# Wide-head attention: the softmax division moved to the probabilities, the attention output produced transposed

## The chip, the core and the metric

The kernel runs as one program on one core of a Trainium2 chip. The engines of the core are TensorE (matrix products and transposes, into PSUM), VectorE, ScalarE, GpSimd and SyncE (DMA). They run side by side, each through its own queue in order, and are held together by semaphores. The metric is the device time of one execution in microseconds; lower is better.

## The reference

Four layers, each an attention (or mixture of experts) on a context and a feed-forward part, act on 32 x 64 tokens of width 128. The change touches one of these parts, the wide-head attention of the second layer, with 16 heads of 64 dimensions:

```python
def _L1_xattn_ref(x, context, ln_gamma, ln_beta, w_q, w_kv, w_out, b_out, gate):
    xn = _layernorm(x, ln_gamma, ln_beta)
    q = (xn @ w_q).reshape(B, SQ, 16, 64)
    kv = context @ w_kv
    k, v = jnp.split(kv, 2, axis=-1)        # each reshaped to (B, SK, 16, 64)
    scores = jnp.einsum('bqhd,bkhd->bhqk', q * SCALE, k)
    attn = jax.nn.softmax(scores, axis=-1)
    out = jnp.einsum('bhqk,bkhd->bqhd', attn, v).reshape(B, SQ, 1024)
    out = out @ w_out + b_out
    return out * jnp.tanh(gate[0])

x = x + _L1_xattn_ref(_layernorm(x), ctx_1024, ...)
```

There are 64 queries and 64 keys per sequence, and everything is float32.

## The kernel before

`wide_head_attention` (L575 to L894) works on 16 tiles of 128 tokens, a tile being two sequences (index b). The heads go in pairs: c counts the eight pairs and u the head of a pair. A software pipeline of 21 steps brings tile n into step n; each engine runs the same loop (`pipeline`, L48) over its own list of stages, written out by hand in its `step` function, and a stage in step n works on tile n, n - 1 and so on down to n - 4. The first seven steps and the last ones are unrolled.

TensorE's list (L741 to L760) is: `scores` of tile n - 2 (L694), `turn_x` of n - 1 (L668), `turn_probs` of n - 3 (L705), `queries` of n - 1 (L680), `turn_out` of n - 4 (L731), `keys` of n (L643), `weigh_values` of n - 3 (L720), `project` of n - 4 (L738), `values` of n - 2 (L658). Each product in float32 appears in the trace as two passes, each with a load of its weights. Scores and weighing use the array as four quarters of 64 x 64, the values as two halves of 128 x 64, the others whole. Scores and weighing put the row half u into bank u of their PSUM pair and the sequence b onto the partitions 64 b to 64 b + 63.

ScalarE (L767 to L811) moves results from PSUM to SBUF: `xnT`, the turned probabilities `probT`, `qT`, the turned output `oT` (L798), `kT`, and then takes the exponential of the next probabilities (L811). VectorE (L837 to L888) makes the two layer norms, the maximum (L848) and the subtraction (L850) on the scores, the sum of the probabilities (L860), its reciprocal (L862), the multiplication of the weighted values by it (L867, from PSUM `pO` into `on`), the bias and the gated addition to X (L873, L875), and the copies of `v` (L888). GpSimd makes the two powers for the norms and a copy of the context.

PSUM has three pairs of banks here: `pS` for scores, `pP` shared by turned probabilities, turned output and projection, `pO` for weighted values; J0 and J1 are shared by queries, keys, values and `turn_x`. A tile is therefore turned, weighed and projected under waits that keep these banks apart (for example L700 to L703 and L725 to L729). The weights, among them `w_out` as `w["o"]` (L2427), are loaded by SyncE at the start of the program (L2565), and all engines wait once for all of these loads before the second part of the program.

## Time and profile before

| | us |
|---|---|
| median of 3 runs (lowest to highest) | 997.4 (996.21 to 999.2) |
| the profiled execution | 998.37 |
| its span | 996.5 |
| TensorE busy in the span | 783.5 (79%) |
| VectorE busy | 651.3 (65%) |
| ScalarE busy | 468.0 (47%) |
| GpSimd busy | 371.2 (37%) |
| stage of the changed function | 149.9 to 349 |

The mean granted clock of TensorE over the span was 0.875 of full speed. The span is the time from the first to the last instruction of the program; the time of an execution lies a little above it. The page cuts the span into 40 equal slices of 24.9 us, and gives for each the busy share of each engine, the granted clock and the DMA traffic; the stage of the changed function fills the slices 7 to 14. In all rows PE is TensorE's matmuls, PEld its weight loads, DVE VectorE, ACT ScalarE, POOL GpSimd; L and a number is the line of the kernel; a shape like 128*64 128x512 is the size of the array used and the operand that streams through it.

### The profile page before, as it was taken

What the parts mean: (1) busy time and instruction counts of PE and PEld (TensorE: products, weight loads), DVE (VectorE), ACT (ScalarE), POOL (GpSimd) and SP (SyncE); (2) the same over time, 40 slices, a digit from 0 to 9 for tenths busy, and PEclk for the clock granted to TensorE, in tenths of its full rate; (3) what the DMA queues carried; (4) which work ended last, traced back from release to release, by engine and by line L of the source; (5) the groups of instructions that cost most, each with busy time, mean ns of one, the idle gap of its engine ahead of it and who ended that gap; (6) DMA issues with size and microseconds to landing.
All of it is one profiled execution on the core that took longest, in us unless ns stands there. A gap on an engine that the chain in (4) does not pass through costs nothing.

```text
span 996.5 us, 24233 instructions
## 1 busy us (share of the span) xinstructions
PE 783.5 (79%) x8057; PEld 646.9 (65%) x8057; DVE 651.3 (65%) x1641; ACT 468.0 (47%) x948; POOL 371.2 (37%) x470
## 2 busy tenths in 40 slices
PE   6998889999999879998299983479893499849005
PEld 3776788888888668996298872379883266633005
DVE  3886765777777677776655336633334699967895
ACT  3786425544555244443066541046562166615753
POOL 5663602111110080110367772047773466310800
PEclk9999698999999969999699996569997599958557
DMA  6300000000000000004434224011214000000001
GB/s 190 97 0 1 1 1 2 2 3 1 0 0 2 1 1 22 20 18 144 125 95 115 76 48 114 21 30 52 53 52 108 1 3 0 1 0 0 0 0 43
DMA packets 49218, 36.06 MB, mean 36 GB/s; under 512 B 7665, under 2 KB 44978, under 8 KB 49138
## 3 DMA queue, kind: packets, MB, share of 16 engines
q1 hardware_dynamic: 43420, 24.45, 8.7%
q0 software_dynamic: 4992, 10.23, 3.8%
q8 instruction: 48, 0.79, 0.3%
q10 hardware_dynamic: 726, 0.33, 0.1%
q14 instruction: 32, 0.26, 0.1%
HBM read 26.73 MB, written 8.26 MB: 35 GB/s over the span
## 4 chain that ended last, share of the span: by engine, by line
PE 55%; DVE 18%; POOL 11%; issue 7%; ACT 4%; DMA 3%; DVEq 1%; ACTq 1%; SPq 0%; POOLq 0%
PE psum L1140 7%; POOL y_scratch L1903 5%; POOL E_rows L1895 5%; PE psum L738 3%; PE psum L680 3%; PE psum L643 3%; PE psum L1781 3%; PE psum L658 3%; PE psum L373 2%; PE psum L2078 2%; PE psum L347 2%; PE psum L317 2%; DVE X L1986 2%; PE psum L1109 2%; PE psum L1806 2%
## 5 line engine op out<-in xcount | busy, mean ns | idle before, releaser
L1781 PE MATMUL psum<-E_XT,E_weights 128*128 128x128 f32 x780 | 104.1, 282 | 1.5 <-DVE E_XT L1931 0.8
L1781 PEld LDWEIGHTS psum<-E_XT,E_weights 128*128 128x128 f32 x780 | 96.9, 198 | 2.9 <-DVE E_XT L1931 1.5
L1895 POOL DMA_INDIRECT E_rows<-rows_scratch,route_token_of x78 | 76.5, 981 | 58.0 <-DVE route_token_of L1614 29.9
L1903 POOL DMA_INDIRECT y_scratch<-E_y,route_place_of x78 | 77.9, 998 | 32.5 <-issue 20.7
L1397 DVE SCALAR_TENSOR_TENSOR X<-psum,E_gates,X 128x128 f32<-128x128 f32 x256 | 71.8, 344 | 26.3 <-PE psum L1140 25.9
L493 POOL TENSOR_TENSOR A_kexp<-A_kT,hmask 128x512 f32<-128x512 f32 x64 | 66.4, 1058 | 27.6 <-ACT A_kT L414 27.6
L1140 PEld LDWEIGHTS psum<-E_w,E_h 128*128 128x128 f32 x512 | 67.9, 194 | 11.4 <-ACT E_h L1226 5.9
L1226 ACT ACTIVATE E_h<-psum,cols 128x512 f32<-128x512 f32 x64 | 43.8, 687 | 61.5 <-PE psum L1111 61.5
L1140 PE MATMUL psum<-E_w,E_h 128*128 128x128 f32 x512 | 68.8, 278 | 4.6 <-ACT E_h L1226 3.9
L198 POOL TENSOR_TENSOR rstd<-vareps,nhalf 128x4 f32<-128x4 f32 x24 | 24.7, 1031 | 124.1 <-DVE vareps L192 124.1
L1862 ACT ACTIVATE E_h<-psum,cols 128x128 f32<-128x128 f32 x156 | 44.5, 368 | 55.4 <-PE psum L1781 55.4
L215 PE MATMUL psum<-ident,xn 128*128 128x128 f32 x80 | 21.5, 423 | 56.2 <-DVE xn L206 49.6
L1946 DVE TENSOR_TENSOR E_h<-E_sg,psum 128x384 f32<-128x384 f32 x39 | 21.6, 554 | 50.0 <-PE psum L1781 42.2
L215 PEld LDWEIGHTS psum<-ident,xn 128*128 128x128 f32 x80 | 14.6, 220 | 60.9 <-DVE xn L206 33.8
L1806 PE MATMUL psum<-L1w,E_h 128*128 x312 | 43.9, 284 | 7.5 <-issue 6.2
L461 ACT ACTIVATE A_prob<-A_prob 128x1024 f32<-128x1024 f32 x32 | 33.8, 1056 | 26.9 <-DVE A_prob L558 26.5
L1806 PEld LDWEIGHTS psum<-L1w,E_h 128*128 128x128 f32 x312 | 37.8, 191 | 12.8 <-issue 12.3
L150 POOL TENSOR_TENSOR A_A_inner_rstd<-A_A_inner_vareps,nhalf 128x1 f32<-128x1 f32 x16 | 8.8, 549 | 96.1 <-DVE A_A_inner_vareps L144 96.1
L2067 PE MATMUL psum<-ident,Q_amax_rows 128*1 128x128 f32 x5 | 1.8, 350 | 52.2 <-DVE Q_amax_rows L2174 52.2
L1777 PE MATMUL psum<-ident,E_rows 128*128 128x128 f32 x78 | 22.5, 289 | 24.8 <-DMA E_rows<-rows_scratch,route_token_of 24.7
L223 ACT ACTIVATE XNT<-psum 128x512 f32<-128x512 f32 x20 | 11.9, 595 | 63.3 <-PE psum L215 63.3
L347 PE MATMUL psum<-ident,A_prob 128*128 128x128 f32 x256 | 35.9, 286 | 7.1 <-ACT A_prob L461 7.0
(320 smaller groups left out, 2133.5 us busy)
## 6 DMA issues: line engine op xcount, KB each, us to landing
routed_back<-y_scratch SPq DMA_DIRECT2D x16, 256.0 KB, 4.6
E_first<-in_L_xattn_W SPq DMA_DIRECT2D x1, 2048.0 KB, 8.9
L1w<-in_L_xattn_W SPq DMA_DIRECT2D x8, 256.0 KB, 4.6
rows_scratch<-xn SPq DMA_DIRECT2D x8, 256.0 KB, 2.3
E_w<-in_L_ffn_routed_w SPq DMA_DIRECT2D x28, 64.0 KB, 1.8
E_raw<-in_L_ffn_w_down SPq DMA_DIRECT2D x8, 176.0 KB
E_rows<-rows_scratch,route_token_of POOLq DMA_INDIRECT x78, 2.9
y_scratch<-E_y,route_place_of POOLq DMA_INDIRECT x78, 2.3
```

Of the source, the lines that this page charges most:

```text
L215: tr = pe.transpose(self.bank[:, i * P:(i + 1) * P], self.m.xn[:, g * GT + i, :], self.m.ident[:, :])
L347: tr = pe.transpose(pP[:, c // 4, c % 4 * P:c % 4 * P + P], prob[:, p, 2 * c:2 * c + 2, :].rearrange("p h k -> p (h k)"), m.ident[:, :])
L461: act.activation(pr, pr, ACT.Exp, scale=scale).then_inc(prob_ready.sem, 1)
L493: ke = pool.tensor_tensor(kexp[:, p, b], kk.broadcast_to([P, HP, S]), m.hmask[:, :].rearrange("p (h o) -> p h o", o=1).broadcast_to([P, HP ...
L1140: mm = pe.matmul(y_bank(e, g)[:, i * P:(i + 1) * P], h[:, g % 2, c, i * P:(i + 1) * P], w2[:, p, c, :], start=(c == 0 and i == 0), stop=(c ...
L1226: act.activation(h[:, g % 2, c, :], ring[(C * g + c) % 4], spec["func"], bias=spec["b1"][:, bass.ds(e * C + c, 1)]).then_inc(h_ready.sem, 1)
L1397: st = dve.scalar_tensor_tensor(out=m.X[:, t, :], in0=y_bank(e, g)[:, i * P:(i + 1) * P], scalar=gates[:, t, bass.ds(e, 1)], in1=m.X[:, t, :],
L1781: mm = pe.matmul(out[:, c * P:(c + 1) * P], WE[:, p, (k0 + c) * P:(k0 + c + 1) * P], XT[:, p, :], start=True, stop=True)
L1806: mm = pe.matmul(Y[p][:, 0:P], h[:, p, c, :], W2[:, bass.ds(e, 1), c, :].rearrange("p o d -> p (o d)"), start=c == 0, stop=c == C - 1)
L1862: ac = act.activation(h[:, p, c, :], m.banks[2 + i % 3][:, c * P:(c + 1) * P], spec["func"], bias=spec["b1"][:, bass.ds(e * C + c, 1)])
L1895: pool.indirect_dma_start(out=xg[:, i % 4, :], out_offset=None, in_=rows[:, :], in_offset=bass.IndirectOffsetOnAxis(ap=disp.token_of[:, i: ...
L1903: pool.indirect_dma_start(out=yrows[:, :], in_=y[:, i % 3, :], in_offset=None, out_offset=bass.IndirectOffsetOnAxis(ap=disp.place_of[:, i: ...
```

## The change

Before, the probabilities were turned and used without division; the weighted values came out with tokens on partitions, were multiplied by the reciprocal of the sum on the way from PSUM, and were then turned a second time (`turn_out`) so that the head dimensions lay on partitions for the projection.

After the change VectorE multiplies the probabilities themselves by the reciprocal of their sum, in SBUF and in place, at the head of its step; the turn of the probabilities waits for this. In the weighing the operands change places: `v` is the stationary one and `probT` streams, so that the result lies with the head dimensions on partitions and the tokens along the row. Sequence b goes to bank b of `pO`; the head u of a pair goes to the partition half (u + b) % 2, so for b = 1 the two heads of a pair lie exchanged. ScalarE copies this straight into `oT`, at the head of its step. `turn_out`, `on` and a semaphore go away.

The projection runs per sequence: each product has 64 stationary columns (the tokens of one sequence) and goes to the partitions of that sequence. For b = 1 it uses a second copy of `w_out` whose halves of 64 rows are exchanged, in a new tile loaded by two more DMAs at the start.

The orders change. TensorE: scores, `turn_x`, `project`, queries, keys, `turn_probs`, values, `weigh_values`. ScalarE: `oT`, `xnT`, `qT`, `kT`, `probT`, exponential. VectorE: sum, reciprocal and multiplication, then bias and addition to X, and then the norms, the maximum, the subtraction and the copies as before. The waits that guard the shared banks follow.

```diff
--- before.py
+++ after.py
@@ -600,14 +600,13 @@
         mx = sb("mx", [P, 2, H])
         sm = sb("sm", [P, 2, H])
         rc = sb("rc", [P, 2, H])
-        on = sb("on", [P, 2, H * dh])
-        oT = sb("oT", [P, 2, HP, P])
+        oT = sb("oT", [P, 2, 2, HP, S])
         tmp = sb("tmp", [P, 2, P])
 
     J0, J1 = m.banks[0], m.banks[1]
     pS, pP, pO = m.wide[0], m.wide[1], m.wide[2]
     sv = pS.rearrange("p u (c k) -> p u c k", k=S)
-    ov = pO.rearrange("p u (c d) -> p u c d", d=dh)
+    ov = pO.rearrange("p b (c q) -> p b c q", q=S)
 
     def by_bank(x):
 
@@ -625,7 +624,7 @@
     scores_ready, mx_ready, sub_ready = signal("scores_ready", NT), signal("mx_ready", NT), signal("sub_ready", NT)
     prob_ready, probT_ps, probT_ready = signal("prob_ready", NT), signal("probT_in_psum", 2 * NT), signal("probT_ready", 2 * NT)
     o_ps, sm_ready, rc_ready, on_ready = signal("o_in_psum", NT), signal("sm_ready", NT), signal("rc_ready", NT), signal("on_ready", NT)
-    oT_ps, oT_ready, out_ps, tmp_ready = signal("oT_in_psum", 2 * NT), signal("oT_ready", 2 * NT), signal("out_in_psum", NT), signal("tmp_ready", NT)
+    oT_ready, out_ps, tmp_ready = signal("oT_ready", 2 * NT), signal("out_in_psum", NT), signal("tmp_ready", NT)
     x_done = signal("x_done", NT)
     L.done = x_done(NT)
     LO, HI, END = 7, NT - 1, NT + 5
@@ -696,11 +695,9 @@
             mm.then_inc(scores_ready.sem, 1)
 
         def turn_probs(t, p):
-            pe.wait_ge(*prob_ready(t + 1))
-            if past(t, 2):
-                pe.wait_ge(*tmp_ready(t - 1))
-            elif past(t, 1):
-                pe.wait_ge(*probT_ready(2 * t))
+            pe.wait_ge(*on_ready(t + 1))
+            if past(t, 1):
+                pe.wait_ge(*tmp_ready(t))
             for c in range(HP):
                 tr = pe.transpose(pP[:, c // 4, c % 4 * P:c % 4 * P + P],
                                   prob[:, p, 2 * c:2 * c + 2, :].rearrange("p h k -> p (h k)"), m.ident[:, :])
@@ -711,31 +708,23 @@
             pe.wait_ge(*probT_ready(2 * t + 2))
             pe.wait_ge(*v_ready(2 * t + 2))
             if past(t, 1):
-                pe.wait_ge(*on_ready(t))
+                pe.wait_ge(*oT_ready(2 * t))
             apart(pe, m)
             for c in range(HP):
                 for b in range(2):
                     for u in range(2):
                         rows, toks = slice(u * S, (u + 1) * S), slice(b * S, (b + 1) * S)
-                        mm = pe.matmul(pO[toks, u, c * dh:(c + 1) * dh], probT[rows, p, c, toks], v[rows, p, b, c, :],
+                        x = (u + b) % 2
+                        mm = pe.matmul(ov[x * dh:(x + 1) * dh, b, c, :], v[rows, p, b, c, :], probT[rows, p, c, toks],
                                        start=True, stop=True)
             mm.then_inc(o_ps.sem, 1)
-
-        def turn_out(t, p):
-            pe.wait_ge(*on_ready(t + 1))
-            if before_end(t, 1):
-                pe.wait_ge(*probT_ready(2 * t + 4))
-            else:
-                pe.wait_ge(*tmp_ready(t))
-            for c in range(HP):
-                tr = pe.transpose(pP[:, c // 4, c % 4 * P:c % 4 * P + P], on[:, p, c * P:(c + 1) * P], m.ident[:, :])
-                if c % 4 == 3:
-                    tr.then_inc(oT_ps.sem, 1)
 
         def project(t, p):
             pe.wait_ge(*oT_ready(2 * t + 2))
             for c in range(HP):
-                mm = pe.matmul(pP[:, 0, 0:P], oT[:, p, c, :], w["o"][:, c, :], start=(c == 0), stop=(c == HP - 1))
+                for b in range(2):
+                    mm = pe.matmul(pP[b * S:(b + 1) * S, 0, 0:P], oT[:, p, b, c, :], w["o"][b][:, c, :],
+                                   start=(c == 0), stop=(c == HP - 1))
             mm.then_inc(out_ps.sem, 1)
 
         def step(n, p):
@@ -744,20 +733,18 @@
                 scores(n - 2, p)
             if live(n - 1):
                 turn_x(n - 1, q)
-            if live(n - 3):
-                turn_probs(n - 3, q)
+            if live(n - 4):
+                project(n - 4, p)
             if live(n - 1):
                 queries(n - 1, q)
-            if live(n - 4):
-                turn_out(n - 4, p)
             if live(n):
                 keys(n, p)
             if live(n - 3):
-                weigh_values(n - 3, q)
-            if live(n - 4):
-                project(n - 4, p)
+                turn_probs(n - 3, q)
             if live(n - 2):
                 values(n - 2, p)
+            if live(n - 3):
+                weigh_values(n - 3, q)
 
         pipeline(pe, step, LO, HI, END)
 
@@ -766,6 +753,14 @@
 
         def step(n, p):
             q = 1 - p
+            if live(n - 4):
+                t = n - 4
+                act.wait_ge(*o_ps(t + 1))
+                if past(t, 2):
+                    act.wait_ge(*out_ps(t - 1))
+                for b in range(2):
+                    act.activation(oT[:, p, b, :, :].rearrange("p c q -> p (c q)"), pO[:, b, :],
+                                   ACT.Copy).then_inc(oT_ready.sem, 1)
             if live(n - 1):
                 t = n - 1
                 act.wait_ge(*xnT_ps(t + 1))
@@ -773,6 +768,22 @@
                     act.wait_ge(*q_ps(2 * t - 2))
                 act.activation(xnT[:, q, :], J0[:, 0:P], ACT.Identity, bias=w["beta"],
                                scale=w["gamma"]).then_inc(xnT_ready.sem, 1)
+            if live(n - 1):
+                t = n - 1
+                if past(t, 2):
+                    act.wait_ge(*scores_ready(t - 1))
+                for j in range(2):
+                    act.wait_ge(*q_ps(2 * t + j + 1))
+                    act.activation(qT[:, q, 4 * j:4 * j + 4, :].rearrange("p c q -> p (c q)"), (J1, J0)[j],
+                                   ACT.Copy).then_inc(q_ready.sem, 1)
+            if live(n):
+                t = n
+                if past(t, 2):
+                    act.wait_ge(*scores_ready(t - 1))
+                for j in range(2):
+                    act.wait_ge(*k_ps(2 * t + j + 1))
+                    act.activation(kT[:, p, 4 * j:4 * j + 4].rearrange("p c b k -> p (c b k)"), (J1, J0)[j],
+                                   ACT.Copy).then_inc(k_ready.sem, 1)
             if live(n - 3):
                 t = n - 3
                 if past(t, 2):
@@ -781,30 +792,6 @@
                     act.wait_ge(*probT_ps(2 * t + half + 1))
                     act.activation(probT[:, q, 4 * half:4 * half + 4, :].rearrange("p c q -> p (c q)"),
                                    pP[:, half, :], ACT.Copy).then_inc(probT_ready.sem, 1)
-            if live(n - 1):
-                t = n - 1
-                if past(t, 2):
-                    act.wait_ge(*scores_ready(t - 1))
-                for j in range(2):
-                    act.wait_ge(*q_ps(2 * t + j + 1))
-                    act.activation(qT[:, q, 4 * j:4 * j + 4, :].rearrange("p c q -> p (c q)"), (J1, J0)[j],
-                                   ACT.Copy).then_inc(q_ready.sem, 1)
-            if live(n - 4):
-                t = n - 4
-                if past(t, 2):
-                    act.wait_ge(*out_ps(t - 1))
-                for j in range(2):
-                    act.wait_ge(*oT_ps(2 * t + j + 1))
-                    act.activation(oT[:, p, 4 * j:4 * j + 4, :].rearrange("p c q -> p (c q)"), pP[:, j, :],
-                                   ACT.Copy).then_inc(oT_ready.sem, 1)
-            if live(n):
-                t = n
-                if past(t, 2):
-                    act.wait_ge(*scores_ready(t - 1))
-                for j in range(2):
-                    act.wait_ge(*k_ps(2 * t + j + 1))
-                    act.activation(kT[:, p, 4 * j:4 * j + 4].rearrange("p c b k -> p (c b k)"), (J1, J0)[j],
-                                   ACT.Copy).then_inc(k_ready.sem, 1)
             if live(n - 2):
                 act.wait_ge(*sub_ready(n - 1))
                 pr = prob[:, p].rearrange("p h k -> p (h k)")
@@ -836,6 +823,24 @@
 
         def step(n, p):
             q = 1 - p
+            if live(n - 3):
+                t = n - 3
+                dve.wait_ge(*prob_ready(t + 1))
+                dve.tensor_reduce(sm[:, q, :], prob[:, q], AX, ALU.add).then_inc(sm_ready.sem, 1)
+                dve.wait_ge(*sm_ready(t + 1))
+                dve.reciprocal(rc[:, q, :], sm[:, q, :]).then_inc(rc_ready.sem, 1)
+                dve.wait_ge(*rc_ready(t + 1))
+                dve.tensor_tensor(prob[:, q], prob[:, q],
+                                  rc[:, q, :].rearrange("p (h o) -> p h o", o=1).broadcast_to([P, H, S]),
+                                  ALU.mult).then_inc(on_ready.sem, 1)
+            if live(n - 4):
+                t = n - 4
+                dve.wait_ge(*out_ps(t + 1))
+                xt = tile_of(m.X, t)
+                dve.tensor_tensor(tmp[:, p, :], pP[:, 0, 0:P], w["bo"], ALU.add).then_inc(tmp_ready.sem, 1)
+                dve.wait_ge(*tmp_ready(t + 1))
+                dve.scalar_tensor_tensor(out=xt, in0=tmp[:, p, :], scalar=w["gate"], in1=xt, op0=ALU.mult,
+                                         op1=ALU.add).then_inc(x_done.sem, 1)
             if live(n):
                 outer.apply(dve, x1[:, p, :], tile_of(m.X, n), n, p).then_inc(x1_ready.sem, 1)
                 dve.wait_ge(*x1_ready(n + 1))
@@ -854,26 +859,6 @@
                 inner.apply(dve, xn[:, p, :], x1[:, p, :], n, p).then_inc(xn_ready.sem, 1)
             if live(n + 1):
                 outer.stats(dve, tile_of(m.X, n + 1), n + 1, q)
-            if live(n - 3):
-                t = n - 3
-                dve.wait_ge(*prob_ready(t + 1))
-                dve.tensor_reduce(sm[:, q, :], prob[:, q], AX, ALU.add).then_inc(sm_ready.sem, 1)
-                dve.wait_ge(*sm_ready(t + 1))
-                dve.reciprocal(rc[:, q, :], sm[:, q, :]).then_inc(rc_ready.sem, 1)
-                dve.wait_ge(*rc_ready(t + 1))
-                dve.wait_ge(*o_ps(t + 1))
-                if past(t, 2):
-                    dve.wait_ge(*oT_ps(2 * t - 2))
-                dve.tensor_tensor(by_bank(on[:, q, :].rearrange("p (h d) -> p h d", d=dh)), ov, spread(rc[:, q, :]),
-                                  ALU.mult).then_inc(on_ready.sem, 1)
-            if live(n - 4):
-                t = n - 4
-                dve.wait_ge(*out_ps(t + 1))
-                xt = tile_of(m.X, t)
-                dve.tensor_tensor(tmp[:, p, :], pP[:, 0, 0:P], w["bo"], ALU.add).then_inc(tmp_ready.sem, 1)
-                dve.wait_ge(*tmp_ready(t + 1))
-                dve.scalar_tensor_tensor(out=xt, in0=tmp[:, p, :], scalar=w["gate"], in1=xt, op0=ALU.mult,
-                                         op1=ALU.add).then_inc(x_done.sem, 1)
             if live(n - 5) and tag in m.stats_after:
                 dve.wait_ge(*x_done(n - 4))
                 m.stats_after[tag].tile_stats(dve, n - 5)
@@ -2424,8 +2409,11 @@
                                       ("v", ins["L1_xattn_w_kv"][:, 1024:2048]))):
             w1[k] = wide[:, i, :]
             load(w1[k], src)
-        w1["o"] = wide[:, 3, :].rearrange("p (c d) -> p c d", d=D)
-        load(w1["o"], ins["L1_xattn_w_out"].rearrange("(c p) d -> p c d", p=P))
+        w1["o"] = wide[:, 3, :].rearrange("p (c d) -> p c d", d=D), sb("L1wo_halves_changed", [P, HP, D])[:, :, :]
+        load(w1["o"][0], ins["L1_xattn_w_out"].rearrange("(c p) d -> p c d", p=P))
+        for u in range(2):
+            load(w1["o"][1][u * S:(u + 1) * S, :, :],
+                 ins["L1_xattn_w_out"].rearrange("(c v p) d -> v p c d", v=2, p=S)[1 - u])
         gate_raw, gate = spread("L1gate_raw", ins["L1_xattn_gate"]), sb("L1gate", [P, 1])
         w1["gate"] = gate[:, 0:1]
         gate_ready = sem("gate_ready")
```

## Rows read from the trace of the kernel before

**Rows 1.** One steady step: us, busy PE PEld DVE ACT POOL, PEclk, DMA share, GB/s.
```profile
231.42:243.14 11.72, 11.72 (x203) 9.88 (x202) 8.91 (x19) 5.74 (x10) 1.34 (x3) 1.00 0.00 0
```

**Rows 2.** Chain that ended last, same step: start us, us, engine, tile, line, count.
```profile
231.50 1.09 PE psum L720 x64
232.59 1.98 PE psum L738 x16
234.57 1.87 PE psum L658 x8
236.44 1.09 PE psum L694 x64
237.53 0.26 PE psum L668
237.79 0.87 PE psum L705 x8
238.66 1.89 PE psum L680 x16
240.55 0.87 PE psum L731 x8
241.42 1.79 PE psum L643 x16
```

**Rows 3.** Timeline of that step: start us, us, engine, line, operation, out<-in, count, idle before.
```profile
231.42 1.16 PE L720 MATMUL psum<-A_v,A_probT 64*64 64x64 f32 x64
...
237.46 0.33 PE L668 MATMUL psum<-ident,A_xn 128*128 128x128 f32 x1
...
237.92 0.46 ACT L774 ACTIVATE A_xnT<-psum,cols 128x128 f32<-128x128 f32 x1 [4.84 <-PE psum L668]
...
238.50 2.05 PE L680 MATMUL psum<-A_xnT,L1w 128*128 128x128 f32 x16
...
239.69 0.60 ACT L790 ACTIVATE A_qT<-psum 128x512 f32<-128x512 f32 x1 [0.35 <-PE psum L680]
...
241.08 1.08 ACT L798 ACTIVATE A_oT<-psum 128x512 f32<-128x512 f32 x2
```

**Rows 4.** Timeline of half-array passes: weight loads of the values, a group of attention 0.
```profile
246.69 0.14 PEld L658 LDWEIGHTS psum<-L1w,A_ctx 128*64 128x64 f32 x2 [0.29 <-issue]
247.12 0.14 PEld L658 LDWEIGHTS psum<-L1w,A_ctx 128*64 128x64 f32 x2 [0.28 <-issue]
...
87.30 1.11 PE L373 MATMUL psum<-A_vbd,A_probT 128*64 128x18 f32 x32
```

**Rows 5.** Timeline of VectorE: its two waits, the reciprocal, an earlier operation between SBUF tiles.
```profile
232.81 1.23 DVE L867 TENSOR_TENSOR A_on<-psum,A_rc 128x1024 f32<-128x1024 f32 x1 [1.28 <-PE psum L720]
234.60 0.29 DVE L873 TENSOR_TENSOR A_tmp<-psum,L1bo 128x128 f32<-128x128 f32 x1 [0.57 <-PE psum L738]
...
243.12 0.25 DVE L862 RECIPROCAL A_rc<-A_sm 128x16 f32<-128x16 f32 x1
...
143.44 1.23 DVE L1588 TENSOR_TENSOR route_B<-lane_number,route_lane 128x1024 fp32r<-128x1024 f32 x1 [3.76 <-PE psum L1600]
```

**Rows 6.** Timeline at the two ends of the stage: scores of tiles 1 and 15, last write-back.
```profile
168.31 1.16 PE L694 MATMUL psum<-A_kT,A_qT 64*64 64x64 f32 x64
...
179.22 0.30 PE L668 MATMUL psum<-ident,A_xn 128*128 128x128 f32 x1 [0.87 <-DVE A_v L888]
...
328.04 1.16 PE L694 MATMUL psum<-A_kT,A_qT 64*64 64x64 f32 x64
...
347.60 0.29 DVE L873 TENSOR_TENSOR A_tmp<-psum,L1bo 128x128 f32<-128x128 f32 x1 [3.51 <-PE psum L738]
```

**Rows 7.** As rows 1, in the first attention; first user of all loads.
```profile
35.00:40.00 5.00, 5.00 (x70) 3.51 (x69) 4.42 (x11) 4.03 (x11) 3.35 (x6) 1.00 0.46 140
40.00:45.00 5.00, 5.00 (x76) 3.64 (x78) 4.41 (x11) 4.05 (x11) 3.21 (x5) 1.00 0.02 5
...
98.73 0.19 ACT L2658 ACTIVATE L1gate<-L1gate_raw 128x1 f32<-128x1 f32 x1
```

## Prediction

> **What bounds the kernel now.** I began with the page's slices to find where the changed function runs, then took the busy times of one steady step, then the chain of waits through that step, then the timeline of the same step for the hand-overs between engines, and last the ends of the stage. The stage of `wide_head_attention` lies between 150 and 349 us. In its steady part one step (one tile of 128 tokens entering, one leaving) takes 11.72 us, TensorE is busy through all of it at a granted clock of 1.00, VectorE for 8.91 us, ScalarE for 5.74 us [rows 1]. The chain through a step is TensorE alone, group behind group, and its nine pieces add up to the step: 1.09 + 1.98 + 1.87 + 1.09 + 0.26 + 0.87 + 1.89 + 0.87 + 1.79 = 11.71 us [rows 2]. So work that leaves TensorE's queue shortens the step, until the first engine hand-over in the new order is longer than the TensorE work that covers it.
>
> **What the change takes from TensorE.** `turn_out` goes: eight passes, 0.87 us a step [rows 2]. The order changes, but the number of times that the array changes its shape in a step does not: five before (scores to turns, keys to weighing, weighing to projection, projection to values, values to scores) and five after (scores to turn, turn to projection, projection to queries, turned probabilities to values, values to weighing; weighing and the next scores have one shape). So the work of a step should be 11.71 - 0.87 = 10.84 us, if two groups keep their length.
>
> The projection becomes 32 passes with 64 columns of weights each instead of 16 with 128, in pairs on two halves of the array. No row shows this form with 128 columns streamed. From above: were the pairs to run one behind the other, it would double (1.98 more). From below: were only the streaming of 16 slots left, nothing would be gained over today's 1.79 for sixteen passes. The nearest rows favour equality. The values (same halves, 512 columns) load the weights of the next two passes 0.43 us behind those before [rows 4]; eight passes take 1.87 us [rows 2], four slots of 0.43 and a change of shape, so the pairs run together. And the first attention does exactly 32 such passes with 18 columns in 1.11 us [rows 4], at most 0.07 us for a pair with both its weight loads, less than the 0.11 us for one pass of 128 columns (1.79/16 in rows 2). I take 1.98 as now.
>
> The Trainium skill ("TensorE: Matmul & The Clock Gate", Part 3, The mechanism) says that weight loads run beside matmuls in flight only where the row group differs; by that the projection would show its loads and the sum would be that of the third rival below. The trace disagrees: the loads of the values, all in one row group, begin in the middle of running passes.
>
> The weighing keeps 64 passes of 64 columns on four quarters, with the operands exchanged. I keep 1.09; the other end is a rival below.
>
> **The new hand-over.** After weighing, the result goes through ScalarE (two copies, `oT`) to the projection, with only scores and `turn_x` between. Count from W, the first weighing pass. The last result lands at W + 1.16 [rows 3]. ScalarE starts 0.13 behind a landed result (0.33 after 237.46, then 237.92), its copies of this tile take 1.08, and TensorE follows 0.12 after ScalarE's end (237.92 + 0.46, then 238.50) [rows 3]: W + 2.49. TensorE's own work until then is 1.09 + 1.09 + 0.26 = 2.44 [rows 2]. It waits 0.05 us. VectorE's start behind the same weighing gives a longer hand-over: 232.81 is 1.39 after 231.42, so 0.23 instead of 0.13 [rows 3, 5], and the wait would be 0.15. Nothing excludes that it is nothing. I take 0.05, since ScalarE's own row is nearer. From the projection to the next weighing: 1.98 + 1.89 + 1.79 + 0.87 + 1.87 = 8.40. The step: 2.49 + 8.40 = **10.89 us**, 10.8 to 11.0.
>
> **What has to stay hidden.** Keys now follow queries directly and need the first copy of `qT`: it ends 1.79 after the queries begin (239.69 + 0.60 against 238.50), plus 0.12, against 1.89 of queries [rows 2, 3]: 0.02, nothing. The copies of `probT` stand behind those of `kT` on ScalarE; the values (1.87) cover their 1.08; without cover, about 1.1 a step. Behind the two `oT` copies waits `xnT`; the copies end at W + 2.37, while `turn_x` lands only at 2.18 + 0.33 = W + 2.51, and queries come after the projection.
>
> On VectorE the multiplication moves from PSUM to the probabilities, same 1024 columns; such an operation between SBUF tiles took 1.23 us, as the old one did [rows 5]. VectorE now waits for the projection early in the step, and behind that wait stand the norm, the maximum and subtraction that the next scores need, and the copies of `v`. Of the 11.72 us it now waits 1.28 for weighing and 0.57 for the projection [rows 5], so its work and small gaps are 9.87 at most. It fits into 10.89 with 1.0 to spare; were it 1.0 longer, VectorE would set the step.
>
> SP gets two more loads (0.5 MB together). The loads are quiet at 5 GB/s from 40 us on, and the first user of them that stands for all is ScalarE at 98.73 us [rows 7]. Cost 0; without this cover, near 4 us at the 140 GB/s of the slice before.
>
> **The sum.** Fill: scores of tile 1 start at 168.31 [rows 6] in either version. Then 1.09, the hand-over through `xnT` now uncovered (0.33 + 0.13 + 0.46 + 0.12 = 1.04), 1.79, 1.79, 0.87 and 1.87 + 0.1: W at 8.55. The projection follows 2.49 later; 0.2 more because the copies of `v` are late in this step, as today (TensorE waits 0.87 for them [rows 6]). Twelve steps of 10.89 are 130.7. In the next there are no keys: 8.40 - 1.79 = 6.6 to W, and 1.09 to the end of weighing. Together 8.55 + 2.7 + 130.7 + 6.6 + 1.1 = 149.6 us. Today this stretch ends where the last scores start, at 328.04 [rows 6]: 159.7. Gain 10.1. The drain is 347.60 - 328.04 = 19.6 today [rows 6]. It loses a turn and its copy (0.87 + 1.08) but gets reciprocal and multiplication ahead of the last turn instead of beside it (0.25 + 1.23 [rows 5]); with one more overlap in the step before, I take 1.2 less, bounds 1.0 more and 2.5 less. Gain in all 11.3 us. The profiled execution took 998.4 us (span 996.5, some 1.9 around it), so 987.1. The median of the runs is 997.4, 1.0 lower and inside their spread of 3 us; I keep **987.0**. With the step's 0.1 twelve times, the drain, and 1.5 us for what later stages make of a shifted start, its own range is 984 to 990.
>
> **Rivals.**
> - *The weighing takes turns* (slower). Today row half u writes bank u of `pO`, in scores as in weighing; after, both halves write bank b at once, on different partitions. If the two halves then take turns, the 64 passes cost about 1.0 more (1.09 less the change of shape), on the path twice over: the hand-over starts later too, but it is one delay per tile. 16 x 1.0 gives 987 + 16 = 1003. It decides from 11.3/16 = 0.7 us per tile on. For: no row here shows two row halves in one bank. Against: they write different partitions. Chance 0.11. The Trainium skill states the rule ("TensorEngine Tiling (Array Packing)", Gotcha 1: PSUM Pressure): different row tiles cannot access one PSUM bank at the same time.
> - *A longer round trip.* TensorE and VectorE come close to each other (1.0 of slack), and every wait in the new order is tight (0.02, 0.05, 0.15). If each step loses 0.4 more, fifteen times, 993. Chance 0.13.
> - *Weight loads shown.* The 16 pairs each add their loads, at most 1.11 a tile [rows 4]: 987 + 17.8 = 1005. Against it stand both rows of 4. Chance 0.04.
> - *More than the turn is won.* The first pass behind a wait costs less, and weighing and scores run into one another without a change of shape: 10.7 a step, 984.7 or a little less with the drain's bound, about 983. Chance 0.08.
>
> **How the numbers follow.** The forecast has 0.64. A difference under 0.3% (3 us) is what a measurement of this kernel can't tell from no change. Faster: the forecast, the larger gain, most of the longer round trip: 0.82. Same: the rest of that and milder turns in the weighing: 0.07. Slower: turns in full and shown loads: 0.11. The range takes in the forecast's bounds, the larger gain and the longer round trip, 983.5 to 995, and leaves out the slow rivals.
>
> **What would show it.** In the profile after: no line for `turn_out`; scores starting 10.9 us apart in the steady part at clock 1.00; the weighing's group still near 1.09; the projection's 32 passes near 1.98; an idle piece of 0.05 to 0.15 us ahead of the projection, released by ScalarE's `oT`; VectorE's main wait at the bias addition. The prediction is wrong if the weighing's slots double, if the projection passes 2.6, or if VectorE shows no wait at all.

## Result and profile after

The changed kernel took 993.88 us (median of 20 executions, 989.70 to 1003.74), the kernel before 999.13 us beside it (20 executions): ratio 0.9952, 95% interval 0.9933 to 0.9971, so 2.9 to 6.7 us won. The direction and the range of the prediction held (987.0; 983.5 to 995.0), the size did not: 5.25 us instead of 11.3. Some 1.7 us of the distance between 987.0 and 993.88 is only the base, 997.4 in the three runs shown and 999.13 in these twenty; the rest is the gain that did not arrive. (The sum of the prediction counts its 11.3 from the profiled execution; its 987.0 lies 10.4 below the median of 997.4. The size missed by either count.)

The profiled execution took 994.77 us. Span and busy times, and the granted clock in the slices of the page:

```profile
span 993.0 us, 24451 instructions
PE 777.5 (78%) x8185; PEld 635.8 (64%) x8185; DVE 651.5 (66%) x1641; ACT 470.0 (47%) x948; POOL 372.2 (37%) x470
...
PEclk9999598999999869999599995579997589958557
```

Four steady steps as windows, from scores to scores, with the columns of [rows 1]:

```profile
222.03:233.53 11.50, 11.12 (x218) 8.98 (x210) 9.47 (x19) 6.09 (x11) 1.34 (x3) 1.00 0.02 4
233.53:244.47 10.94, 10.94 (x210) 8.96 (x210) 8.45 (x19) 5.62 (x10) 1.34 (x3) 1.00 0.00 0
244.47:255.96 11.49, 11.12 (x219) 8.98 (x210) 9.47 (x19) 6.08 (x11) 1.34 (x3) 1.00 0.00 0
255.96:266.90 10.94, 10.94 (x210) 8.96 (x211) 8.46 (x19) 5.63 (x10) 1.34 (x3) 1.00 0.00 0
```

Every second step has nearly the forecast's length (10.94 against 10.89; 11.72 before), with TensorE busy all through it. The others are 0.55 longer, and TensorE is idle for 0.38 of that; the scores that start after the idle piece also take longer (1.16 instead of 1.04). The chain of waits shows where (columns of [rows 2]):

```profile
232.05 1.09 PE psum L718 x64
233.15 0.38 issue
233.53 1.16 PE psum L693 x64
234.69 0.26 PE psum L667
234.95 1.90 PE psum L726 x32
236.85 1.98 PE psum L679 x16
238.83 1.93 PE psum L642 x16
240.75 0.87 PE psum L702 x8
241.63 1.87 PE psum L657 x8
243.50 1.09 PE psum L718 x64
244.59 1.04 PE psum L693 x64
```

Between weighing (L718) and the scores (L693) stands "issue": TensorE waits for nothing that another engine does. Two steps make one round of TensorE's loop, and its branch stands exactly there. The sequencer's own instructions at line 52, the loop, in the window 231.9 to 233.6 (operation, count, duration in ns min/median/max, start):

```profile
L52 PEldq ALU_OP  x1: 32/32/32, 232.7 to 232.7; - x1
L52 PEldq COMPARE_BRANCH  x1: 217/217/217, 232.8 to 232.8; - x1
L52 PEldq FUSED_REGOPS  x1: 70/70/70, 233.1 to 233.1; - x1
```

The sequencer is only 0.4 us ahead of the array when it comes to the loop's instructions at 232.7, behind 64 short weighing passes. It branches from 232.8 to 233.0, then has the waits of the scores before it, and issues the first weight load of the scores at 233.49; the array ends weighing at 233.15 and starts again at 233.53. Before, the same branch stands here in the window 228 to 250:

```profile
L52 PEldq COMPARE_BRANCH  x1: 233/233/233, 233.4 to 233.4; - x1
```

At that time the projection still occupied the array until 234.57, and the values behind it, 1.87 us in eight long passes, until 236.44 [rows 2]. A wait for code can be told apart: the trace has no load of instructions between 231.2 and 300.0 us, so the later two gaps of this kind, at 255.59 and 278.01, are not one.

The new hand-over and the engines beside it, as a timeline (columns of [rows 3]):

```profile
234.24 1.23 DVE L833 TENSOR_TENSOR A_prob<-A_prob,A_rc 128x1024 f32<-128x1024 f32 x1
...
235.37 0.27 PE L726 MATMUL psum<-L1w,A_oT 128*64 128x128 f32 x1
235.37 0.14 PEld L726 LDWEIGHTS psum<-L1w,A_oT 128*64 128x64 f32 x1
235.37 0.27 PE L726 MATMUL psum<-L1wo_halves_changed,A_oT 128*64 128x128 f32 x1
...
236.89 0.29 DVE L840 TENSOR_TENSOR A_tmp<-psum,L1bo 128x128 f32<-128x128 f32 x1 [1.43 <-PE psum L726]
...
243.43 1.16 PE L718 MATMUL psum<-A_probT,A_v 64*64 64x64 f32 x64
...
244.65 1.08 ACT L762 ACTIVATE A_oT<-psum 128x512 f32<-128x512 f32 x2 [1.34 <-PE psum L718]
...
245.82 0.32 PE L726 MATMUL psum<-L1w,A_oT 128*64 128x128 f32 x1
```

From the first weighing pass to the projection it is 245.82 - 243.43 = 2.39 us (forecast 2.49). The two halves of a projection pass start at one time and share their slot, with their weight loads beside running passes. VectorE's longest waits are at the bias addition (1.43 here), so it has slack. The two ends of the stage, which answer to [rows 6]:

```profile
168.24 1.16 PE L693 MATMUL psum<-A_kT,A_qT 64*64 64x64 f32 x64
...
176.84 1.16 PE L718 MATMUL psum<-A_probT,A_v 64*64 64x64 f32 x64
...
320.30 1.16 PE L693 MATMUL psum<-A_kT,A_qT 64*64 64x64 f32 x64
...
338.13 0.29 DVE L840 TENSOR_TENSOR A_tmp<-psum,L1bo 128x128 f32<-128x128 f32 x1 [5.88 <-PE psum L726]
...
342.09 0.73 PE L215 MATMUL psum<-ident,xn 128*128 128x128 f32 x4 [4.00 <-DVE xn L206]
```

I call "stage" the time from the scores of tile 1 to the first turn of the next norm (L215). After, it is 342.09 - 168.24 = 173.85 us. Before, the first turn stands in the chain of waits at

```profile
351.55 0.64 PE psum L215 x4
```

so the stage is 351.55 - 168.31 = 183.24 us: **9.4 us won in the stage** of this profile. The span is only 3.5 us shorter. The 5.9 us between are lost behind the stage. The loads answer to [rows 7]:

```profile
35.00:40.00 5.00, 5.00 (x67) 3.58 (x66) 4.44 (x11) 4.04 (x10) 3.46 (x6) 1.00 0.77 193
40.00:45.00 5.00, 5.00 (x72) 3.56 (x71) 4.39 (x11) 4.05 (x11) 3.26 (x6) 1.00 0.49 144
```

The loads run some 4 us longer, and TensorE is busy through both windows as before.

Behind the stage, the granted clock in four windows of 10 us from its end on, of the changed kernel and then of the kernel before (columns of [rows 1]):

```profile
342.10:352.10 10.00, 8.73 (x44) 8.42 (x44) 6.06 (x20) 4.34 (x8) 7.29 (x8) 0.52 0.00 0
352.10:362.10 10.00, 7.39 (x34) 5.68 (x34) 8.28 (x13) 3.83 (x4) 9.92 (x11) 0.80 0.01 2
362.10:372.10 10.00, 7.03 (x33) 6.52 (x34) 7.33 (x27) 4.53 (x7) 0.98 (x2) 0.66 0.04 13
372.10:382.10 10.00, 10.00 (x71) 9.17 (x71) 7.05 (x26) 4.12 (x6) 1.50 (x4) 1.00 0.05 15
```

```profile
351.55:361.55 10.00, 8.73 (x44) 8.52 (x44) 6.07 (x21) 4.34 (x8) 7.38 (x8) 0.57 0.01 2
361.55:371.55 10.00, 9.00 (x34) 7.13 (x33) 7.98 (x13) 3.83 (x4) 9.92 (x11) 0.58 0.00 1
371.55:381.55 10.00, 7.12 (x51) 6.61 (x51) 8.86 (x33) 5.57 (x9) 1.64 (x4) 1.00 0.05 13
381.55:391.55 10.00, 10.00 (x72) 9.18 (x71) 6.75 (x24) 4.45 (x7) 0.75 (x2) 1.00 0.08 22
```

The work is the same. Before, TensorE is at 1.2 GHz (clock 0.5) in most of the first two windows (44 and 34 passes) and at 2.4 GHz in the third (51 passes). After, the clock comes back early in the second window, where the same 34 passes follow whether or not it is high, and falls again in the third, where the first dense expert layer begins: 33 passes instead of 51. From the layer's hundredth pass on, its passes start 2.3 us late against the stage's end. Further back the delay grows: the last attention, some 435 us behind the stage, starts 3.2 us later. Over the whole span TensorE has 262.8 us at 1.2 GHz instead of 249.2.

### The profile page after: what moved, and what is told of

Same layout as the page of the kernel before. It is cut to its first block, busy times and chain, and to the rows that moved or that the text cites. A ratio compares the mean times of both kernels' runs of the same rounds, so it can differ in the third digit from the quotient of the medians.

```text
span 993.0 us, 24451 instructions
## 1 busy us (share of the span) xinstructions
PE 777.5 (78%) x8185; PEld 635.8 (64%) x8185; DVE 651.5 (66%) x1641; ACT 470.0 (47%) x948; POOL 372.2 (37%) x470
## 4 chain that ended last, share of the span: by engine, by line
PE 59%; DVE 17%; POOL 8%; issue 7%; ACT 4%; DMA 4%; DVEq 1%; ACTq 1%; SPq 0%; POOLq 0%
PE psum L1125 7%; PE psum L1766 5%; POOL y_scratch L1888 4%; POOL E_rows L1880 3%; PE psum L642 3%; PE psum L679 3%; PE psum L1791 3%; PE psum L726 3%; PE psum L657 3%; PE psum L373 3%; PE psum L317 2%; PE psum L2063 2%; PE psum L347 2%; PE psum L1096 2%; PE psum L1094 2%
## 5 line engine op out<-in xcount | busy, mean ns | idle before, releaser
L215 PE MATMUL psum<-ident,xn 128*128 128x128 f32 x80 | 21.6, 424 | 55.9 <-DVE xn L206 49.3
L215 PEld LDWEIGHTS psum<-ident,xn 128*128 128x128 f32 x80 | 14.6, 220 | 60.7 <-DVE xn L206 33.8
L1791 PEld LDWEIGHTS psum<-L1w,E_h 128*128 128x128 f32 x312 | 38.7, 194 | 12.0 <-issue 11.9
L223 ACT ACTIVATE XNT<-psum 128x512 f32<-128x512 f32 x20 | 11.9, 595 | 63.0 <-PE psum L215 63.0
## 6 DMA issues: line engine op xcount, KB each, us to landing
routed_back<-y_scratch SPq DMA_DIRECT2D x16, 256.0 KB, 4.9
L1w<-in_L_xattn_W SPq DMA_DIRECT2D x8, 256.0 KB, 4.6
rows_scratch<-xn SPq DMA_DIRECT2D x8, 256.0 KB, 2.3
```

What stands on the lines that cost most here:

```text
L215: tr = pe.transpose(self.bank[:, i * P:(i + 1) * P], self.m.xn[:, g * GT + i, :], self.m.ident[:, :])
L1791: mm = pe.matmul(Y[p][:, 0:P], h[:, p, c, :], W2[:, bass.ds(e, 1), c, :].rearrange("p o d -> p (o d)"), start=c == 0, stop=c == C - 1)
```

## Experiments

Ratios are against the kernel before, timed in the same set of runs: medians 1001.03 (first four), 1000.68 (next four), 999.68 us (last two). A ratio is not the quotient of the two medians; with few executions the two differ. Diffs are against the changed kernel unless said otherwise, and show TensorE's part. The expectations speak of two theories: theory 1, that the long steps come from the loop's branch on TensorE; theory 2, that the stages behind take back a part of what this stage wins, through TensorE's clock.

**The loop written out on TensorE.**

```diff
-        pipeline(pe, step, LO, HI, END)
+        for n in range(END):
+            step(n, n % 2)
```

> The changed kernel with TensorE's loop over the steps of this stage written out, so that there is no branch in its queue; all other engines keep their loops. Theory 1 (the branch): the pieces of 0.2 to 0.55 us before the scores at the five loop boundaries go, every steady step takes 10.9 to 11.0 us, the scores of tiles 3 to 14 span 120.3 instead of 122.45 us, and the stage ends 2.2 us sooner (first turn of the next norm 171.7 after the scores of tile 1, from 173.85). Rival (the gap is a late release by VectorE's subtraction or a full queue behind 128 short instructions): the gaps stay, in every step where they are now. Theory 2 (later stages): the whole time follows the stage only in part, since what follows is set by when TensorE's clock falls; time between 986 and 994.

Measured: 994.14 us, ratio 0.9917 (0.9884 to 0.9951). The stage is 171.56 us, 2.3 less than in the changed kernel and 11.7 less than before. Two steps in a row, as windows:

```profile
223.49:234.38 10.89, 10.89 (x223) 8.87 (x217) 8.98 (x19) 5.85 (x10) 1.34 (x3) 1.00 0.02 5
234.38:245.29 10.91, 10.83 (x223) 8.85 (x217) 8.94 (x19) 5.85 (x10) 1.34 (x3) 1.00 0.01 3
```

The long steps are gone. The five steps that hold a boundary of the loop (its entry, three branches back, its exit) are 2.3 us shorter in sum, and so is the stage: that is what the loop costs the changed order. Without it the step is the forecast's 10.89, and the stage gains 11.7 where the prediction had 11.3. The time of the whole program does not show this clearly: the interval of the ratio overlaps that of the changed kernel.

**The loop kept, the values last.** The other way to cover the branch: in the changed kernel `values` is followed by `weigh_values`; here the turned probabilities come ahead of the keys, and the values stand last, as before. ScalarE's copies of `probT` go ahead of those of `kT`.

```diff
                 queries(n - 1, q)
+            if live(n - 3):
+                turn_probs(n - 3, q)
             if live(n):
                 keys(n, p)
             if live(n - 3):
-                turn_probs(n - 3, q)
+                weigh_values(n - 3, q)
             if live(n - 2):
                 values(n - 2, p)
-            if live(n - 3):
-                weigh_values(n - 3, q)
```

> The changed kernel with another order on TensorE: turned probabilities, keys, weighing, values last; ScalarE copies probT ahead of kT. The values (1.87 us in few, long passes) then stand ahead of the branch and behind the weighing. Theory 1 (the branch, uncovered by the short passes of weighing): no gaps at the loop boundaries, 10.85 to 10.95 us a step, stage 2 to 2.5 us shorter than the changed kernel's. Rival (the gap has to do with the branch alone, whatever stands ahead of it): gaps of 0.5 us remain in front of the scores. Should VectorE be the limit in this order, its copies of v would delay turn_x by 0.2 us or more in each step, and the stage would not be shorter.

Measured: 994.02 us, ratio 0.9911 (0.9879 to 0.9943). All twelve full steps take 10.85 us, none is longer. The stage is 175.05 all the same: the end of it is worse. The last scores come after a step of 10.02 instead of 9.00, because weighing waits 0.9 for `probT` there, and from them to the next norm it is 25.3 us instead of 21.8. A window of that drain with the last weighing and projection:

```profile
332.30:339.10 6.80, 5.54 (x96) 5.11 (x96) 0.00 (x0) 1.08 (x2) 0.00 (x0) 0.52 0.01 2
```

At 1.2 GHz these take 2.02 and 3.58 us instead of 1.20 and 1.99 in the changed kernel's drain. In the profile of the values-last kernel with one turn more (below), whose clock stays high there, the same stretch to the next norm takes 23.2 us instead of 25.3. So the branch is covered, and the end of the stage gives it back: some 2 us to the clock, the rest to the order.

**The loads alone.** The kernel before, with the changed kernel's third tile and its two loads, which nothing reads (diff against the kernel before).

```diff
+        halves = sb("L1wo_halves_changed", [P, HP, D])[:, :, :]
         load(w1["o"], ins["L1_xattn_w_out"].rearrange("(c p) d -> p c d", p=P))
+        for u in range(2):
+            load(halves[u * S:(u + 1) * S, :, :],
+                 ins["L1_xattn_w_out"].rearrange("(c v p) d -> v p c d", v=2, p=S)[1 - u])
```

> The kernel before with nothing but the second copy of w_out: the tile and its two loads, which nobody reads. Theory 2 (what the later stages lose comes from their clock, not from memory): stage as before, 183.2 us from the scores of tile 1 to the first turn of the next norm, time within 0.3% of before. Rival (the moved addresses or the 0.5 MB of loads slow later stages): the stretch behind the stage is some 5 us longer than before's 645 us and the time 1003 or more.

Measured: 1000.10 us, ratio 0.9991 (0.9965 to 1.0018), stage 183.24 as before. No cost of the loads and the tile shows. From the stage's end to the end of the span this profile needs 648.3 us, in the old order, against 645.0 in the one profile of before: a part of what looked like loss behind the stage appears without the changed order.

**The turn alone, cut to a quarter.** The kernel before with two of the eight passes of `turn_out`; the other six turns of the output are left out of the computation (diff against the kernel before).

```diff
             for c in range(HP):
-                tr = pe.transpose(pP[:, c // 4, c % 4 * P:c % 4 * P + P], on[:, p, c * P:(c + 1) * P], m.ident[:, :])
                 if c % 4 == 3:
+                    tr = pe.transpose(pP[:, c // 4, c % 4 * P:c % 4 * P + P], on[:, p, c * P:(c + 1) * P], m.ident[:, :])
                     tr.then_inc(oT_ps.sem, 1)
```

> The kernel before, with two of the eight turns of turn_out left in each tile (the output of the others is left as it stands, so this part of the computation is left out). It shortens the stage by 0.65 us a tile, some 10 us, with no other order, no other tile and no other wait. Theory 2 (later stages give part of any shortening back): stage 10 us shorter, time only 4 to 7 us shorter. Rival (something that belongs to the change itself, its tile, loads or order, makes the later stages longer): the time falls by the whole 10 us.

Measured: 991.31 us, ratio 0.9885 (0.9848 to 0.9921). The stage is 9.5 us shorter (173.71), its steps 10.96 to 11.06, and the time falls by as much (7.9 to 15.2 us by the interval). Work that leaves TensorE's queue in this stage does reach the end; an equal gain in the stage of the changed kernel brought less (2.9 to 6.7).

**One turn more, with the values last, and with the loop written out.** Each is one of the kernels above plus this line, 0.11 us of TensorE a step:

```diff
                 pe.wait_ge(*tmp_ready(t))
+            pe.transpose(pP[:, 0, 0:P], prob[:, p, 0:2, :].rearrange("p h k -> p (h k)"), m.ident[:, :])
```

> The kernel e2_values_last with one turn of probabilities made twice in each tile, so 0.11 us more of TensorE work a tile and nothing else. Theory 2 (the stretch behind the stage depends on where the stage's end falls against the fall of TensorE's clock; in the two traces of the old orders whose end lay 1.2 to 1.35 us ahead of that fall the first expert layer ran 2.0 to 2.5 us sooner than in the four others): a stage 1.4 us longer (176.5 us), the fall of the clock again some 1.3 us behind the stage's end, the first expert layer 2 us or more sooner, and a whole time no longer than e2_values_last's, 992 to 994. Rival (what follows the stage is merely scattered from run to run): 1.5 us longer, 995.

> The kernel e1_unrolled with one turn of probabilities made twice in each tile. Theory 2, as for e5: stage 1.5 us longer (173.1), its end then 1 us or more ahead of the fall of the clock, the first expert layer 2 us sooner, whole time equal to or under e1_unrolled's 994.1. Rival (scatter): 1.5 us longer, 995.6.

Measured: 995.58 us, ratio 0.9948 (0.9924 to 0.9972), with steps of 10.96; and 998.07 us, ratio 0.998 (0.9955 to 1.0005). Neither came free: 1.6 and 3.9 us more than without the turn, in another set of runs. The condition that the expectations set, a stage that ends ahead of the fall of the clock, was met in neither profile: the clock falls 0.5 and 1.9 us before the stage's end. The second is no clean test in any case. Its steps are 11.0, but four take 11.66 to 11.93, and the last 9.88 instead of 8.99, with "issue" of 0.55 to 0.75 us among the scores or ahead of the turn of `x`, so the stage is 176.78 us. Each of these five gaps begins 0.7 us behind the landing of a load of 16 KB of instructions; as most such loads are followed by no gap, that they are the cause is not shown. That later stages swallow some 1.5 us whatever its cause is not borne out.

**Values last, the changed order in the drain.**

```diff
+            if isinstance(n, int) and n >= NT:
+                if live(n - 3):
+                    turn_probs(n - 3, q)
+                if live(n - 2):
+                    values(n - 2, p)
+                if live(n - 3):
+                    weigh_values(n - 3, q)
+                return
```

followed by the order of the values-last kernel.

> The order of e2_values_last in the steps that take in a tile, the order of the changed kernel (turned probabilities, values, weighing) in the last steps, where turned probabilities wait for VectorE. The drain of e2_values_last was 4.5 us longer than the changed kernel's (35.3 against 30.8 us from the scores of tile 14 to the next norm), its steady steps 3 us shorter in sum. Expected: stage near 170.5 us, 12.7 under the kernel before. Theory 2: the whole time falls by 8 to 10 of these. Rival (every us of the stage counts in full): by 12 to 13.

Measured: 989.72 us (988.43 to 990.89), ratio 0.9899 (0.9879 to 0.9919). Stage 170.51, 12.7 less than before. Two steps as windows, then the loop's line on TensorE's sequencer in the window 231 to 234:

```profile
222.49:233.34 10.85, 10.85 (x212) 8.92 (x210) 8.88 (x18) 5.75 (x10) 1.34 (x3) 1.00 0.01 3
233.34:244.19 10.85, 10.85 (x212) 8.92 (x210) 8.96 (x18) 5.75 (x10) 1.35 (x3) 1.00 0.00 0
```

```profile
L52 PEldq COMPARE_BRANCH  x1: 217/217/217, 231.5 to 231.5; - x1
...
L52 PEldq FUSED_REGOPS  x1: 70/70/70, 231.7 to 231.7; - x1
```

The same branch, as long as in the changed kernel, now runs from 231.5 to 231.7 under the values, which occupy the array until 233.3, where the scores follow without a gap. This is the best of the versions, better than both the kernel before and the changed one. To make sure of it:

> The kernel of e7_values_last_old_drain once more, unchanged, for a firmer time beside another set of runs of before. If its first time was no accident, the ratio lies between 0.987 and 0.993 (some 990 us) and the stage at 170.5 to 171.5 us; if it was a lucky set, the ratio comes out at 0.993 to 0.997, like the changed kernel's.

Measured: 988.84 us (986.30 to 992.03), ratio 0.9871 (0.9832 to 0.9910), stage 170.50. The first time was no accident. In the mean of its executions the kernel wins 11.1 and 11.9 us (table below), between the 8 to 10 of theory 2 and the 12 to 13 of its rival.

**The changed kernel once more**, unedited, in the set of the two kernels with one turn more and the first run of the best version.

> The changed kernel once more, beside the other three on one chip. Theory 1: again gaps of 0.2 to 0.55 us at the five loop boundaries and nowhere else, stage 173.9 us. Theory 2: the clock falls 0.4 us behind the stage's end, comes back and falls once more, and the first expert layer is 2.3 us later than in the kernel before; time 5 us under before's. Rival (scatter): the place of the fall and the 2.3 us differ from those of the first profile.

Measured: 995.03 us, ratio 0.9947 (0.9927 to 0.9968), as at first. Its stage is 175.0 us: one step at the loop's start takes 11.42 instead of 11.10 and the last 9.77 instead of 9.00, with "issue" ahead of the turn of `x` and among the scores. So the stage of one and the same program wins 8.2 to 9.4. The clock falls 0.9 us before the stage's end here, not behind it, comes back and falls again; passes of the dense layer are 1.9 us late.

**The old order with the loop written out** (the first edit, in the kernel before).

> The kernel before with TensorE's loop in wide_head_attention written out, as in e1_unrolled but in the old order. If the branch costs TensorE time only where short passes stand ahead of it (in the changed order), the old order, which has eight long passes of the values there, gains nothing from this: the stage stays at 183.2 us within 0.5, and the time within 0.3% of before. If the gain of e1_unrolled came from written-out code as such, or from the branch in any order, the stage shortens by about 2.3 us here too, to 181.

Measured: 1002.66 us, ratio 1.001 (0.998 to 1.0041), stage 182.67, so 0.6 shorter where 0.5 at most was expected. Two steps in a row, as windows:

```profile
226.22:237.85 11.63, 11.63 (x203) 9.87 (x201) 8.91 (x18) 5.75 (x10) 1.34 (x3) 1.00 0.01 3
237.85:249.50 11.65, 11.65 (x204) 9.89 (x202) 9.04 (x18) 5.74 (x10) 1.34 (x3) 1.00 0.01 3
```

The steps inside the loop take 11.63 to 11.64, from scores to scores, instead of 11.70 to 11.72. They gain it alike whether or not a boundary of the loop stands in them, so these 0.6 us in the stage are not the branch; what they are was not tested. Of the branch itself the old order shows no cost, against 2.3 us in the changed one. The cost belongs to what stands ahead of the branch.

**What became of the gain behind the stage.** Each execution comes with the mean granted clock of TensorE over its span. With two levels, the time at 1.2 GHz is 2 x (1 - clock) x span. Over the 65 executions of the kernel before in the three sets beside the experiments it runs from 237 to 280 us, and the time of an execution goes with it: 0.33 us more per microsecond at the lower level (correlation 0.88). One slope for all kernels of this study together is 0.35, which leaves a scatter of 1.5 us. In the table all stand against these 65; the last column is the difference of mean times less 0.35 of the difference in time at 1.2 GHz (standard errors 0.4 to 0.7 us). The first 20 executions of the changed kernel ran in a set of their own, beside executions of before whose clock was not recorded; against those its mean gain is 4.8 us, not the 6.4 of the table.

| kernel (executions) | stage, us against before | mean time, us against 1000.78 | mean us at 1.2 GHz (before 256.0) | at equal time at 1.2 GHz |
|---|---|---|---|---|
| changed (20) | -9.4 | -6.4 | 261.9 | -8.5 |
| changed once more (12) | -8.2 | -5.6 | 262.6 | -7.9 |
| loop written out (7) | -11.7 | -7.3 | 263.3 | -9.8 |
| values last (7) | -8.2 | -7.3 | 262.9 | -9.8 |
| quarter of the turn (6) | -9.5 | -9.5 | 252.3 | -8.2 |
| values last and one turn more (12) | -8.7 | -6.3 | 264.8 | -9.3 |
| loop written out and one turn more (12) | -6.5 | -2.8 | 263.8 | -5.5 |
| values last, changed drain (6) | -12.7 | -11.1 | 258.2 | -11.8 |
| the same once more (6) | -12.7 | -11.9 | 256.0 | -11.9 |
| loads alone (12) | 0.0 | -0.7 | 255.7 | -0.6 |
| old order written out (12) | -0.6 | +1.3 | 257.7 | +0.7 |

The last column follows the stage within 2 us in every row. So at equal time at 1.2 GHz most of what the stage wins arrives, and 0.35 x 6 = 2.1 us of what the changed kernel lacks go with some 6 us more of its execution at 1.2 GHz. The slope is a correlation over executions, and that the clock is the cause was not tested. Not every shorter stage pays: the quarter of the turn and the best version stay near 256. Nor do the windows behind the stage tell these kernels apart. The best version's profile has the same second fall, with the same 33 passes:

```profile
360.00:370.00 10.00, 7.00 (x33) 6.49 (x34) 7.32 (x27) 4.53 (x7) 1.02 (x2) 0.66 0.04 12
```

In it, and in the quarter of the turn, passes of the dense layer are 2.3 us late as well, and the old order written out shows a second fall too. So that place is not what sets the changed kernel apart; where its additional time at 1.2 GHz comes from was not found, and stays open.

## Why the prediction was right in direction and wrong in size

- **What bounds the stage.** Right. TensorE's queue set the step before and after, and the gain came from what left it. The quarter of the turn, which removes work and nothing else, shows it alone.
- **The step.** 10.89 was forecast. Seven steps of the changed kernel have no boundary of the loop: five take 10.86 to 10.94, one 11.04, one 11.10. With the loop written out they take 10.88 to 10.94, but for one of 11.29. Its terms: the hand-over 2.39 instead of 2.49, with no wait for `oT` that shows in the steady steps, where 0.05 was forecast, the projection 1.90 instead of 1.98, queries 1.98 instead of 1.89, keys 1.93 to 1.99 instead of 1.79. The errors all but cancel, which is luck; queries and keys each take about 0.1 more behind their new neighbours.
- **"Twelve steps of 10.89".** This step of the sum failed. It took the steps as one kind and asked only which engine hand-overs the moved groups leave uncovered. The loop's branch on TensorE's own queue, a cost that the sum put at nothing, is moved past nothing in the diff, yet what stands ahead of it changed from 8 long passes to 64 short ones. Five steps carry 0.2 to 0.6 us each and the stage loses 2.3, shown from two sides: written out, the gain is 11.7; with the values last again, the steps are even. The control in the old order gains nothing at the loop's boundaries.
- **Fill and drain.** Weighing of tile 0 starts 176.84 - 168.24 = 8.60 after the scores of tile 1 (forecast 8.55). The drain from the last scores to the last write-back is 338.13 - 320.30 = 17.83, 1.7 less than today's 19.6 (forecast 1.2 less).
- **"1.5 us for what later stages make of a shifted start".** Its size failed too. About 2.1 us go with more time at 1.2 GHz, and between two single profiles 5.9 are lost behind the stage, of which a part is scatter (the old order alone shows 645.0, 648.3 and 649.4 us from the stage's end to the end of the span in three profiles). What the cause is stays open.
- **What has to stay hidden.** Right. VectorE waits 1.43 at the bias addition; the loads show no cost, in the profile or alone; no wait for `probT` or `qT` shows in the steady steps.
- **The weighing takes turns.** Refuted: 1.09 us for the 64 passes, as before. The Trainium skill's rule in "TensorEngine Tiling (Array Packing)", Gotcha 1: PSUM Pressure, would have shown here as a group of some 2 us; the runs differ from it, with two row halves writing one bank at once on different partitions.
- **Weight loads shown.** Refuted: the projection's 32 passes take 1.90, with the loads of the next pair 0.14 long inside passes of 0.27. Here too the rule in "TensorE: Matmul & The Clock Gate", Part 3, of the Trainium skill and the trace differ, as [rows 4] had suggested.
- **A longer round trip.** Its time, 993, is the nearest to the result, but its mechanism is not what happened: the extra time is not in the waits between TensorE and VectorE, and half the steps have none of it.
- **More than the turn is won.** Not so for the changed kernel. The best version wins 12.7 us in the stage, by even steps of 10.85 and a drain of 21.8 us, not by the mechanism of this rival.

So the forecast's 11.3 us was right for the order as such, in the stage, which the written-out loop shows (11.7). In the kernel as it stands, the way to the last scores takes 320.30 - 168.24 = 152.1 us instead of the 149.6 of the sum, about 2.4 more, nearly all of it the loop; the drain gives 0.5 back, so the stage wins 9.4. Of that a mean of 6.4 us arrives against the 65 executions, and 4.8 against its own 20; 2.1 of the difference go with the clock, and the rest lies within what sets and single profiles scatter.

## What to carry to other kernels

When the order of work on an engine changes inside a loop, list what stands ahead of the loop's branch on each engine as one more neighbour that changed: here eight long passes (1.87 us) hid the branch, 64 short ones (1.09 us) did not, and the mend was to choose which group comes last. A gain won in one stage should be read at that stage's own end first. When the total then disagrees, compare executions at equal time at each granted clock before looking for a lost gain in the program.

## What was not expected of the hardware

- The loop's branch on TensorE makes a step 0.55 us longer when 64 short weighing passes stand ahead of it (1.09 us in all, one every 17 ns), and costs nothing that shows when 8 passes of the values do (1.87 us). The branch instruction itself is 217 ns in the changed kernel and in the best version, and 233 ns in the kernel before.
- Quarter-array passes of both row halves, which write one PSUM bank at once on different partitions, ran side by side: 64 passes in 1.09 us, four every 0.058 us.
- TensorE fell to 1.2 GHz a second time 21 us behind the shortened stage, and the second fall met the dense layer: 33 passes in a 10 us window instead of 51. Executions of one program differ by up to 44 us in their time at 1.2 GHz, and take 0.33 us more for each microsecond of it.
- A longer written-out instruction stream was not free either: with one more turn in it, four full steps and the last waited 0.55 to 0.75 us at "issue".
